# Moving one identity matrix, five small vector steps and one tile's first projections from a scan block into the tokenizer block before it

## The chip, the core and the metric

The kernel runs on one NeuronCore of a Trainium2 chip. The metric is device time in microseconds (us) for one launch. The kernel before the change takes 613.81 us (median of 3 runs, 613.57 to 614.54).

## What is computed

A small vision tower runs on x of shape (32, 64, 64, 64). First comes a tokenizer: the 64x64 pixels of an image become 256 tokens, each the mean of a 4x4 patch plus an attention over the patch's 16 pixels. Then a gated linear scan along the 256 tokens, with a residual. Then a tree-shaped feed-forward layer, in which each token walks down a binary tree of 255 nodes.

```python
h = tok(x)                                   # (32, 256, 64)
def attn(x):                                 # on layernorm(h)
    x_proj = x @ Wx + bx
    Bm, C = split(x @ Wbc + bbc)
    A_bar = exp(-softplus(x @ Wd + bd))      # the step product gives delta = x @ Wd
    u = (1.0 - A_bar) * Bm * x_proj
    h = scan(h_t = A_bar_t * h_(t-1) + u_t)
    return (C * h) @ Wy + by
h = h + attn(layernorm(h))
h = h + ffn(layernorm(h))                    # tree of depth 7, per token
```

## The kernel before, in words

Two images make one tile of 256 tokens on 128 partitions, so there are 16 tiles. The kernel has two blocks. A block gives every engine (PE for matmuls, DVE, ACT, POOL, and SP for DMA) one instruction stream that is written out by hand; semaphores order the engines among each other. At the end of a block all engines meet in a barrier before the next one begins.

**The tokenizer block** (`tokenizer`) runs a software pipeline over t = 0 to 19 with tiles in several stages at once. In its last three rounds the pipeline runs empty, and part of the next block's work already stands there, for the first scan tiles: PE has `centre_first`, `variance_first`, `delta_first`, `inputs_first` and `outputs_first`; ACT has a list of activations after its loop; DVE has `normalise_first`, `scan_first`, `delta_limit` and `bias_parts`. Tile 0's whole scan is made there, tile 1's norm and its step product (`delta_first(1)`), and tile 2's mean and variance. The last work of the block itself is that of tile 15: POOL's folds, PE's `out_mm(15)`, DVE's `finish(15)`. In DVE's last round, `bias_parts` (five short steps that round the tree's biases) stands between tile 0's scan and `finish(15)`.

**The second block** (`scan_and_route` and `mix_blocks`) has its steps per scan tile i = 2c + k in a fixed order that loops over c. The guard `live(c, k, first)` leaves out a step for those tiles that the tokenizer block has already made.

- PE: `project_y` (y @ Wy, then the identity matrix times h1 added in PSUM: the residual), `project_d` (the step product delta), `project_bx` (two projections, B and x), `project_c`, `centre3`, `spread3`, `score`, and two transposes.
- ACT: `delta_kept` (the Relu that floors delta), `delta_exp`, `soft_plus`, `decay_exp`, `complement` make A_bar and 1 - A_bar; `log_var2` and `recip_std2` end a norm; `residual` moves the sum to `h2`.
- DVE: `normalise2`, `gate` (waits for `project_bx`), `drive_in`, `scan` (two instructions, one per image), `gate_y` (releases the next `project_y`).
- POOL: 26 small constants one after the other (`step`, each waits for the one before), the first two of which make the identity matrix `ident` (L1185, L1186). PE's first `project_y` and the transposes wait for `CONST_LN` = 2 of them. SP waits for `CONST_ALL` = 12 of them, then fills a buffer in HBM and loads the tree's weights `wt`. Later POOL scatters the token rows to HBM by group, and the last stage (`mix_blocks`) reads them back group by group.

Scratch of the second block's first steps lies in the pixel buffer `x_px` (three slots of one tile each), which is why many operands are named `x_px` in the profile. The PSUM banks are s_proj (`b_p2`), s_delta (`b_d`), s_ln (`b_l2`, `b_l3`), s_logits and s_turn.

Of the kernel before, what the change touches and what calls it, by code (L numbers as in the profile page):

```python
# [24 lines left out]
P = 128  # L25
# [19 lines left out]
def front(nc, ctx, banks, x):  # L45

    f = {}
    for slot, parts in ((1, (("w_p", (4, N_ST), F32), ("w_d", (2, N_ST), F32), ("w_y", (C,), F32), ("b_p", (5,), F32), ("top_d", (1,), F32), ("top", (1,), F32),
                             ("eps", (1,), F32), ("part_above", (2,), F32), ("xn2", (2, TOK), F32), ("mag", (2 * TOK,), F32), ("decay", (2, 2 * TOK), F32),
                             ("om", (2, 2 * TOK), F32))),  # L50
                        (2, (("w1", (256,), F32), ("b1", (256,), F32), ("b1_rest", (256,), F32), ("b1_part", (2, 256), BF16),
                             ("b1_sum", (256,), BF16), ("sq2", (TOK,), F32), ("r2", (TOK,), F32), ("drive", (2 * TOK,), F32), ("states", (2 * TOK,), F32),
                             ("y", (2 * TOK,), F32))),
                        (0, (("lg", (2, 8, 256), F32),))):
# [16 lines left out]
    for n in ("zeroed loaded negated parts mask centred2 squared2 var2 ln2 rstd2 norm2 proj_bx proj_c proj_d "  # L71
              "below_top exp_delta softplus decayed one_minus gated driven scanned gated_y").split():
        f["is_" + n] = ctx.enter_context(nc.semaphore("r_" + n))
    return f
# [5 lines left out]
def half(b):  # L80
    return slice(C * b, C * b + C)


def tokenizer(nc, ctx, A, h1, avg, cen, x, f):
# [222 lines left out]
    def _(act):  # L307
# [183 lines left out]
        act.wait_ge(f["is_centred2"], 3)  # L491
        a.activation(sq2[:, :], b_l2[:, 0:TOK], ACT.Square).then_inc(f["is_squared2"], 1)

    @block.gpsimd
    def _(pool):
# [66 lines left out]
        def part_masks():  # L562
# [5 lines left out]
            for b in range(2):  # L568
                for k in range(2):
                    pool.wait_ge(mask, n)  # L570
                    g.affine_select(out=above[:, k:2], in_=above[:, k:2], compare_op=ALU.not_equal, fill=0.0, base=-C * b - k, pattern=[[0, 2 - k]], channel_multiplier=1).then_inc(mask, 1)
                    n += 1

        for t in range(TILES + 4):
# [12 lines left out]

    @block.vector
    def _(v):
# [168 lines left out]
        def normalise_first(i):  # L758

            v.wait_ge(f["is_rstd2"], i + 1)  # L760
            d.tensor_tensor(f["xn2"][:, i, :], b_l2[:, 0:TOK], f["r2"][:, :], ALU.mult).then_inc(f["is_norm2"], 1)

# [17 lines left out]
        for t in range(TILES + 4):  # L780
            first = t == TILES + 2
            qk_mul(t - 2, 5)
            va_mul(t - 3, 0)
            qk_mul(t - 2, 6)
            q_var(t - 1)
            qk_mul(t - 2, 7)
            va_mul(t - 3, 1)
            scale_scores(t - 2)
            q_scale(t - 1)
            if t - 5 <= LAST_EARLY:  # L790
                finish(t - 5)
# [24 lines left out]
            if t == TILES:  # L816
                zero_front()
            if first:
                normalise_first(1)
                scan_first()  # L820

    @block.tensor
    def _(pe):
# [139 lines left out]
        def delta_first(i):  # L963

            if i == 0:
                pe.wait_ge(f["is_loaded"], FRONT_LOADS)
            else:
                pe.wait_ge(f["is_below_top"], i)
            pe.wait_ge(f["is_norm2"], i + 1)
            for b in range(2):  # L970
                j = mm(b_d[:, TOK * b:TOK * b + TOK], f["w_d"][:, b, :], f["xn2"][:, i, :], start=True, stop=True)
            j.then_inc(f["is_proj_d"], 1)
# [10 lines left out]
        def outputs_first():  # L983

            pe.wait_ge(f["is_driven"], 1)
            for b in range(2):
                j = mm(b_p2[:, b, 0:TOK], f["w_p"][half(b), 2, :], f["xn2"][half(b), 0, :], start=True, stop=True)
            j.then_inc(f["is_proj_c"], 1)

        for t in range(TILES + 4):  # L990
# [52 lines left out]
            if t == 0:  # L1043
                repeat_average(4)
            spread(t - 2, 2)


# [23 lines left out]
def scan_and_route(nc, ctx, banks, A, h1, avg, cen, f, wt, gid, row0, ident, mixing, rows_d):  # L1071
# [9 lines left out]
    sq3, r3 = (sb(n, [P, TOK]) for n in ("sq3", "r3"))  # L1081
    xn3, h2 = (sb(n, [P, 2, TOK]) for n in ("xn3", "h2"))
    pay = sb("pay", [P, 2, QC, ROW])
# [28 lines left out]
    centred3, squared3, var3, ln3, rstd3, norm3 = (sem(n + "3") for n in "centred squared var ln rstd norm".split())  # L1112
    y_out, h2_ready = sem("y_out"), sem("h2_ready")
    h_rows, h_kept, x_rows, x_kept, logits, logits_kept = (sem(n) for n in "h_rows h_kept x_rows x_kept logits logits_kept".split())
# [61 lines left out]
    def _(pool):  # L1176
# [7 lines left out]

        step(g.memset(ident[:, :], 0.0))  # L1185
        step(g.affine_select(out=ident[:, :], in_=ident[:, :], compare_op=ALU.not_equal, fill=1.0, base=0, pattern=[[-1, P]], channel_multiplier=1))  # L1186
        step(g.memset(hot[:, QC, :], 0.0))
# [91 lines left out]
    def _(act):  # L1279
# [12 lines left out]
        def log_var2(c, k):  # L1292

            if not live(c, k, 2):
                return
            i = 2 * c + k
            act.wait_ge(var2, i + 1)
            if i > 0:
                act.wait_ge(norm2, i)
            a.activation(r2[:, :], b_l2[:, TOK:2 * TOK], ACT.Ln, bias=eps[:, :]).then_inc(ln2, 1)  # L1300

        def recip_std2(c, k):

            if not live(c, k, 2):
                return
# [3 lines left out]
        def delta_kept(c, k):  # L1309

            if not live(c, k, 1):
                return
# [6 lines left out]
        def delta_exp(c, k):  # L1319

            if not live(c, k, 1):
                return
# [3 lines left out]
        def soft_plus(c, k):  # L1326

            if not live(c, k, 1):
                return
# [3 lines left out]
        def decay_exp(c, k):  # L1333

            if not live(c, k, 1):
                return
# [6 lines left out]
        def complement(c, k):  # L1343

            if not live(c, k, 1):
                return
# [6 lines left out]
        def residual(c, k):  # L1353

            if not live(c):
                return
# [115 lines left out]
    def _(v):  # L1472
# [4 lines left out]
        def normalise2(c, k):  # L1477

            if not live(c, k, 2):
                return  # L1480
# [212 lines left out]
    def _(pe):  # L1693
# [18 lines left out]
        def project_bx(c, k):  # L1712

            if not live(c, k, 1):
                return
# [19 lines left out]
        def project_d(c, k):  # L1735

            if not live(c, k, 2):
                return
# [8 lines left out]
        def project_y(c, k):  # L1747

            if not live(c):
# [9 lines left out]
        def turn_h(c, k):  # L1759
# [4 lines left out]
            pe.wait_ge(h2_ready, i + 1)  # L1764
            if i == 0:
                pe.wait_ge(consts, CONST_LN)
            if k == 1:
# [396 lines left out]
def program(nc, A, out):  # L2164
    rows_d = nc.dram_tensor("rows_by_group", ((SPARE + 1) * BLK, ROW), F32, kind="Internal").ap()
    with ExitStack() as top:
# [7 lines left out]
        gid, row0 = (top.enter_context(nc.sbuf_tensor(n, [1, P], I32)) for n in ("gid", "row0"))  # L2174
        ident = top.enter_context(nc.sbuf_tensor("ident", [P, P], F32))
        mixing = [top.enter_context(nc.sbuf_tensor("m_" + n, shape, dt)) for n, shape, dt in
# [39 lines left out]
```

## Time and profile before

| | before |
|---|---|
| median of 3 runs | 613.81 us (613.57 to 614.54) |
| the profiled execution, its own time | 614.98 us |
| its span, first to last instruction | 613.2 us |
| PE, DVE, ACT, POOL busy | 94%, 86%, 75%, 74% |
| chain that ended last | PE 35%, POOL 4%, DVE 4%, issue 3%, SPq 1% of the span |
| granted TensorE clock, mean | 0.979 of full speed |
| end of the tokenizer block | about 318.5 us into the span |

The page cuts the span into 40 slices of 15.3 us, and each digit is a share in tenths (9 is 90% or more). PE is busy at 9 tenths nearly everywhere. The three slices from 291 to 337 us, around the end of the tokenizer block, are an exception: PE is busy at 7, 6 and 8 tenths, and the granted clock is at 8 tenths. These two lines of the page show it:

```profile
PE   7999999999999999999768999999869999999995
...
PEclk9999999999999999999888999999997999999999
```

"us" columns are times since the start of the span. In a timeline row the bracket at the end tells how long the engine had been idle before, and what released it. "PEclk" is the granted TensorE clock as a share of 2.4 GHz; 0.50 is 1.2 GHz.

### The profile page before, as it was taken

How to read it: one execution, taken by the hardware profiler on the slowest of the kernel's cores; microseconds unless marked ns; L12 is line 12 of the kernel's file. 1: busy time of each engine (PE TensorE's matmuls, PEld its weight loads, DVE VectorE, ACT ScalarE, POOL GpSimd, SP SyncE). 2: the span in 40 equal slices, each digit the busy share in tenths (PEclk: the TensorE clock that was granted, in tenths of full speed). 3: DMA queues.
4: the chain of work that ended last, by engine and by line, in shares of the span. 5: the costliest groups of instructions: out<-in, count | busy, mean ns of one | idle time of the engine just before them, and what ended most of it. 6: DMA issues, size and time to landing. Idle time of an engine off the chain costs nothing. (4 is left out here: it accounts for less than half of the span.)

```text
span 613.2 us, 16030 instructions
## 1 busy us (share of the span) xinstructions
PE 574.5 (94%) x5276; PEld 302.4 (49%) x5276; DVE 526.6 (86%) x1029; ACT 462.1 (75%) x968; POOL 454.0 (74%) x458
## 2 busy tenths in 40 slices
PE   7999999999999999999768999999869999999995
PEld 4322333333322332322235666666537888888884
DVE  3589999999999999999764899999988988988983
ACT  3998888888888888886245888888656777777772
POOL 6856998899988989866675057777777767667676
PEclk9999999999999999999888999999997999999999
DMA  7423333332233333000006992101123333223200
GB/s 273 164 122 139 139 138 138 138 110 74 94 138 138 139 138 136 22 1 12 5 0 199 206 167 65 53 35 40 40 72 105 81 84 86 72 68 75 68 19 1
DMA packets 49602, 58.19 MB, mean 95 GB/s; under 512 B 31932, under 2 KB 44836, under 8 KB 47544
## 3 DMA queue, kind: packets, MB, share of 16 engines
q1 hardware_dynamic: 44120, 49.23, 27.1%
q0 software_dynamic: 5120, 6.99, 3.4%
q10 hardware_dynamic: 288, 1.05, 0.4%
q8 instruction: 39, 0.64, 0.4%
q14 instruction: 35, 0.29, 0.2%
HBM read 50.19 MB, written 10.28 MB: 99 GB/s over the span
## 5 line engine op out<-in xcount | busy, mean ns | idle before, releaser
L845 PE MATMUL s_proj<-x_px,w_kv 64*64 64x512 f32 x256 | 130.4, 609 | 0.0
L841 PE MATMUL s_proj<-x_px,w_kv 64*64 64x512 f32 x256 | 129.3, 605 | 0.8 <-ACT v_sb L419 0.7
L2158 POOL DMA_INDIRECT out<-orow,m_rows x96 | 94.2, 981 | 42.0 <-issue 36.6
L1268 POOL DMA_INDIRECT rows_by_group<-r_pay,r_slot_i x64 | 73.6, 1151 | 32.2 <-DVE r_slot_i L1591 9.8
L509 POOL TENSOR_TENSOR half_px<-x_px 128x1024 f32<-128x1024 f32 x30 | 71.4, 2379 | 27.6 <-DMA x_px<-in_x 27.6
L530 POOL TENSOR_TENSOR pre<-va 128x1024 f32<-128x1024 f32 x32 | 76.2, 2381 | 19.5 <-DVE va L631 17.8
L615 DVE TENSOR_TENSOR qk<-s_proj,q 128x512 f32<-128x512 f32 x128 | 86.5, 677 | 3.8 <-ACT q L375 1.9
L631 DVE TENSOR_TENSOR va<-b_a,v_sb 128x1024 f32<-128x1024 f32 x62 | 75.6, 1220 | 7.9 <-PE b_a L875 7.9
L2127 PE MATMUL s_delta<-m_xsT,m_w_cur 128*64 128x128 f32 x1152 | 71.6, 274 | 0.0
L320 ACT ACTIVATE x_sq<-x_px 128x1024 f32<-128x1024 f32 x64 | 67.5, 1055 | 4.1 <-PE b_x L912 4.1
L872 PE MATMUL b_a<-a_sb,e_sw 64*64 64x512 f32 x124 | 64.2, 598 | 3.8 <-DVE a_sb L701 1.9
L844 PE MATMUL s_ln<-x_px,w_kv 64*64 64x512 f32 x128 | 67.0, 603 | 0.0
L843 PE MATMUL s_ln<-x_px,w_kv 64*64 64x512 f32 x128 | 67.0, 603 | 0.0
L2127 PEld LDWEIGHTS s_delta<-m_xsT,m_w_cur 128*64 128x64 f32 x1152 | 65.2, 138 | 0.0
L873 PE MATMUL b_a<-a_sb,e_sw 64*64 64x512 f32 x124 | 64.9, 604 | 0.0
L875 PE MATMUL b_a<-a_sb,e_sw 64*64 64x512 f32 x124 | 64.2, 598 | 0.0
L874 PE MATMUL b_a<-a_sb,e_sw 64*64 64x512 f32 x124 | 64.2, 598 | 0.0
L841 PEld LDWEIGHTS s_proj<-x_px,w_kv 64*64 64x64 f32 x256 | 30.2, 133 | 65.4 <-issue 38.0
L844 PE MATMUL s_delta<-x_px,w_kv 64*64 64x512 f32 (+1 forms) x128 | 60.4, 552 | 0.0
L843 PE MATMUL s_delta<-x_px,w_kv 64*64 64x512 f32 (+1 forms) x128 | 60.4, 552 | 0.0
L2077 ACT ACTIVATE m_w_cur<-wt 128x448 f32 x96 | 50.5, 570 | 1.2
L419 ACT ACTIVATE v_sb<-s_delta 128x512 f32<-128x512 f32 x64 | 38.1, 596 | 13.6 <-PE s_delta L853 7.0
(318 smaller groups left out, 1754.4 us busy)
## 6 DMA issues: line engine op xcount, KB each, us to landing
x_px<-in_x SPq DMA_DIRECT2D x15, 2048.0 KB, 7.6
m_rows<-rows_by_group SPq DMA_DIRECT2D x96, 72.0 KB, 1.9
wt<-in_w2T SPq DMA_DIRECT2D x8, 512.0 KB
rows_by_group<-rows_by_group SPq DMA_DIRECT2D x1, 2286.0 KB, 9.7
out<-orow,m_rows POOLq DMA_INDIRECT x96, 2.3
x_px<-in_x ACTq DMA_DIRECT2D x2, 512.0 KB, 5.9
x_px<-in_x SPq DMA_DIRECT2D x2, 512.0 KB, 7.0
rows_by_group<-r_pay,r_slot_i POOLq DMA_INDIRECT x64
```

Source lines behind the costliest of these rows:

```text
L320: a.activation(x_sq[:, 2 * part:2 * part + 2, :], x[:, t % NX, 1024 * part:1024 * part + 1024].rearrange("p (j n) -> p j n", n=CH), ACT.Sq ...
L509: g.tensor_tensor(half_px[:, s, :, :], v[:, s, 0:2, :], v[:, s, 2:4, :], ALU.add).then_inc(done["px_halved"], 1)
L530: g.tensor_tensor(p1, v[:, :, 0:2, :], v[:, :, 2:4, :], ALU.add).then_inc(done["halved"], 1)
L615: d.tensor_tensor(qk[:, slot(n), :].rearrange("p (h s w) -> p h s w", s=S, w=HW), b_k[n % 2][:, :].rearrange("p (h s w) -> p h s w", s=S, ...
L631: d.tensor_tensor(va[:, at:at + 3:2, :], spread_bank(t, i)[:, :, :], v_sb[:, t % 2, n:n + 2, :], ALU.mult).then_inc(done["va_ready"], 1)
L841: mm(b_k[i][HI, :], w_kv[LO, 0, :], px(t, j, LO), start=True, stop=True)
L843: mm(b_v[i][LO, cols], w_kv[LO, 1, :], px(t, j, LO)[:, cols], start=True, stop=True)
L844: mm(b_v[i][HI, cols], w_kv[HI, 1, :], px(t, j, HI)[:, cols], start=True, stop=True)
L845: mm(b_k[i][LO, :], w_kv[HI, 0, :], px(t, j, HI), start=True, stop=True).then_inc(done["kv_product"], 1)
L1268: g.indirect_dma_start(rows_d, bass.IndirectOffsetOnAxis(ap=slot_i[:, c % 2, k:k + 1], axis=0), pay[:, c % 2, k, :], None).then_inc(scatte ...
L2127: t = mm(ob[C * h:C * h + C, 0:P], w_cur[:, i + h, u, :], data, start=u == 0, stop=u == KT)
L2158: nc.gpsimd.indirect_dma_start(out_d, bass.IndirectOffsetOnAxis(ap=rows[:, i, ID0:ID0 + 1].bitcast(I32), axis=0), orow[:, i, :], None, bou ...
```

## The change

It touches the last round of the tokenizer block and the first round of the second block.

- The **identity matrix** moves from POOL's constants to POOL's tokenizer stream (`identity`, after `part_masks`), into scratch in `x_px`. The counters of the constants fall by two.
- **bias_parts** moves on DVE from just ahead of `finish(15)` to two rounds earlier, behind `normalise_first(0)`.
- ACT, after its loop: tile 1's Relu, Exp, Ln, decay and 1 - decay; tile 2's Ln and Exp of the norm; tile 0's `residual` (now to `h2` in `x_px`); tile 2's Relu (the floor).
- DVE, after `scan_first`: `normalise_first(2)`.
- PE, after its loop: `residual_first` (tile 0's first output and residual), `delta_first(2)` (tile 2's step product), `inputs_second` (tile 1's two projections).
- The same steps leave the second block: the third argument of `live` goes up by one or two.

```diff
             if t == TILES + 1:
                 part_masks()
+                identity()
...
+        def identity():
+            ident, made = f["ident"], f["is_ident"]
+            slot_free(pool, TILES - 2)
+            g.memset(ident[:, :], 0.0).then_inc(made, 1)
+            pool.wait_ge(made, 1)
+            g.affine_select(out=ident[:, :], in_=ident[:, :], compare_op=ALU.not_equal, fill=1.0, ...
...
         a.activation(sq2[:, :], b_l2[:, 0:TOK], ACT.Square).then_inc(f["is_squared2"], 1)
+        act.wait_ge(f["is_proj_d"], 2)
+        a.activation(mag[:, :], b_d[:, :], ACT.Relu, scale=-1.0, bias=f["top_d"][:, :]).then_inc(f["is_below_top"], 1)
...
+        act.wait_ge(f["is_var2"], 3)
+        act.wait_ge(f["is_norm2"], 2)
+        a.activation(r2[:, :], b_l2[:, TOK:2 * TOK], ACT.Ln, bias=eps2[:, :]).then_inc(f["is_ln2"], 1)
...
+        act.wait_ge(f["is_y_out"], 1)
+        a.activation(f["h2"][:, 0, :], b_p2[:, 0, TOK:2 * TOK], ACT.Identity, bias=b_p[:, 4:5]).then_inc(f["is_h2_ready"], 1)
+        act.wait_ge(f["is_proj_d"], 3)
+        a.activation(mag[:, :], b_d[:, :], ACT.Relu, scale=-1.0, bias=f["top_d"][:, :]).then_inc(f["is_below_top"], 1)
...
             va_mul(t - 3, 3)
-            if t == TILES + 3:
-                bias_parts()
             if t >= TILES + 2:
                 finish(t - 4)
...
                 delta_limit()
                 normalise_first(0)
+                bias_parts()
...
                 normalise_first(1)
                 scan_first()
+                normalise_first(2)
...
+        def residual_first():
+            pe.wait_ge(f["is_gated_y"], 1)
+            pe.wait_ge(f["is_ident"], 2)
+            for b in range(2):
+                mm(b_p2[half(b), 0, TOK:2 * TOK], f["w_y"][:, :], f["y"][:, TOK * b:TOK * b + TOK], start=True, stop=False)
+            mm(b_p2[:, 0, TOK:2 * TOK], f["ident"][:, :], h1[:, 0:TOK], start=False, stop=True).then_inc(f["is_y_out"], 1)
+        def inputs_second():
+            pe.wait_ge(f["is_norm2"], 2)
+            pe.wait_ge(f["is_h2_ready"], 1)
...
             spread(t - 2, 2)
+        residual_first()
+        delta_first(2)
+        inputs_second()
...
-    CONST_LN, CONST_ROUTE, CONST_ALL, CONST_TABLE, CONST_MIX = 2, 9, 12, 20, 26
+    CONST_ROUTE, CONST_ALL, CONST_TABLE, CONST_MIX = 7, 10, 18, 24
...
         def project_bx(c, k):
-            if not live(c, k, 1):
+            if not live(c, k, 2):
...
         def project_d(c, k):
-            if not live(c, k, 2):
+            if not live(c, k, 3):
...
         def project_y(c, k):
-            if not live(c):
+            if not live(c, k, 1):
                 return
             pe.wait_ge(gated_y, 2 * c + k + 1)
-            if 2 * c + k == 0:
-                pe.wait_ge(consts, CONST_LN)
```

On PE, around the branch out of the tokenizer block. Before, the block ends with `out_mm(15)` (b_x), and the first four rows behind the two branches are `project_y(0)`, its identity matmul, `project_d(2)` and `project_bx(1)`:

```order
L961 MATMUL s_ln<-x_px,avg 128x256
L946 MATMUL b_x<-pre,w_in 64x256
L947 MATMUL b_x<-pre,w_in 64x256
L2171 UNCONDITIONAL_BRANCH
L1692 UNCONDITIONAL_BRANCH
L1756 MATMUL s_proj<-x_px 64x256 x2
L1757 MATMUL s_proj<-h,ident 128x256
L1744 MATMUL s_delta<-x_px 128x256 x2
L1722 MATMUL s_proj<-x_px 128x256 x4
L1794 MATMUL s_ln<-r_h,cen 128x256
```

And in the changed kernel, the same place:

```order
L992 MATMUL s_ln<-x_px,avg 128x256
L977 MATMUL b_x<-pre,w_in 64x256
L978 MATMUL b_x<-pre,w_in 64x256
L1026 MATMUL s_proj<-x_px 64x256 x2
L1027 MATMUL s_proj<-h,x_px 128x256
L1002 MATMUL s_delta<-x_px 128x256 x2
L1035 MATMUL s_proj<-x_px 128x256 x4
L2216 UNCONDITIONAL_BRANCH
L1741 UNCONDITIONAL_BRANCH
L1839 MATMUL s_ln<-x_px,cen 128x256
```

The four rows have moved to this side of the branches; their order, and that of all else on PE, is the same.

On DVE, the end of the tokenizer block. Before, the five rows of `bias_parts` (CAST and SCALAR_TENSOR_TENSOR) stand ahead of `finish(15)` (h), and tile 2's `normalise2` is the first row of the second block:

```order
L778 SCALAR_TENSOR_TENSOR x_px<-s_proj,x_px 128x512
L748 CAST x_px<-x_px 128x256
L750 SCALAR_TENSOR_TENSOR x_px<-x_px 128x256
L752 CAST x_px<-x_px 128x256
L754 SCALAR_TENSOR_TENSOR x_px<-x_px 128x256
L756 CAST x_px<-x_px 128x256
L727 TENSOR_TENSOR h<-b_x,h 128x256
L2171 UNCONDITIONAL_BRANCH
L1471 UNCONDITIONAL_BRANCH
L1486 TENSOR_TENSOR x_px<-s_ln,x_px 128x256
L1495 SCALAR_TENSOR_TENSOR x_px<-s_proj,x_px 128x512
```

And in the changed kernel:

```order
L809 SCALAR_TENSOR_TENSOR x_px<-s_proj,x_px 128x512
L792 TENSOR_TENSOR x_px<-s_ln,x_px 128x256
L755 TENSOR_TENSOR h<-b_x,h 128x256
L2216 UNCONDITIONAL_BRANCH
L1520 UNCONDITIONAL_BRANCH
L1544 SCALAR_TENSOR_TENSOR x_px<-s_proj,x_px 128x512
```

The normalisation of tile 2 has come ahead of `finish(15)`, the five rows are gone from here, and tile 1's `gate` is the first DVE row of the second block.

## Rows read from the trace of the kernel before

**Rows 1.** The page's chain that ended last, by engine.

```profile
PE 35%; POOL 4%; DVE 4%; issue 3%; SPq 1%; DMA 0%; POOLq 0%; DVEq 0%; ACT 0%
```

**Rows 2.** The chain in order of time: start us, us, engine, tile, line.

```profile
319.62 1.12 PE s_proj L1756 x4
...
323.61 1.51 PE s_proj L1722 x8
...
325.14 0.76 DVE x_px L1495
...
330.73 0.63 PE s_proj L1757 x2
...
336.88 0.86 PE s_delta L1744 x4
...
342.45 1.06 PE s_proj L1722 x8
```

**Rows 3.** Timeline of PE, tokenizer's end and second block: start us, us.

```profile
295.52 0.64 PE L872 MATMUL b_a<-a_sb,e_sw 64*64 64x512 f32 x1 [1.85 <-DVE va L631]
...
311.83 0.59 PE L971 MATMUL s_delta<-x_px 128*128 128x256 f32 x2
...
313.20 0.70 PE L961 MATMUL s_ln<-x_px,avg 128*128 128x256 f32 x2
...
316.18 0.38 PE L947 MATMUL b_x<-pre,w_in 64*64 64x256 f32 x1
...
330.08 0.65 PE L1756 MATMUL s_proj<-x_px 128*64 128x256 f32 x4 [1.92 <-DVE x_px L1525]
```

**Rows 4.** Windows: PE, PEld, DVE, ACT, POOL busy, PEclk, DMA share, GB/s.

```profile
304.00:317.60 13.60, 9.75 (x56) 4.51 (x52) 10.94 (x15) 4.74 (x9) 10.60 (x8) 1.00 0.00 0
317.60:324.40 6.80, 4.78 (x14) 2.91 (x16) 1.25 (x4) 4.72 (x10) 4.51 (x16) 0.50 0.01 2
...
331.30:334.70 3.40, 3.40 (x15) 1.82 (x14) 0.42 (x1) 1.38 (x3) 0.76 (x3) 0.50 0.70 230
```

**Rows 5.** Timeline of DVE.

```profile
302.87 1.23 DVE L631 TENSOR_TENSOR va<-b_a,v_sb 128x1024 f32<-128x1024 f32 x1 [1.71 <-PE b_a L875]
...
315.48 0.75 DVE L778 SCALAR_TENSOR_TENSOR x_px<-s_proj,x_px 128x512 f32<-128x512 f32 x1
316.15 0.28 DVE L748 CAST x_px<-x_px 128x256 bf16<-128x256 f32 x1
...
318.04 0.42 DVE L727 TENSOR_TENSOR h<-b_x,h 128x256 f32<-128x256 f32 x1
...
326.71 2.52 DVE L1514 TENSOR_TENSOR_SCAN x_px<-x_px 128x256 f32<-128x256 f32 x2
...
361.42 1.27 DVE L1514 TENSOR_TENSOR_SCAN x_px<-x_px 128x256 f32<-128x256 f32 x2
```

**Rows 6.** Timeline of ACT, the scan's first tiles in the tokenizer block.

```profile
305.45 0.69 ACT L475 ACTIVATE x_px<-s_delta,x_px 128x512 f32<-128x512 f32 x1 [5.60 <-PE s_delta L971]
...
309.28 0.47 ACT L488 ACTIVATE x_px<-s_ln,x_px 128x256 f32<-128x256 f32 x1 [0.27 <-PE s_ln L961]
```

**Rows 7.** Timeline of POOL.

```profile
284.17 2.38 POOL L530 TENSOR_TENSOR pre<-va 128x1024 f32<-128x1024 f32 x1 [3.67 <-DVE va L631]
...
318.82 0.20 POOL L1185 MEMSET ident<- 128x128 f32 x1 [2.97 <-POOLq L2171]
...
321.81 1.80 POOL L1197 MEMSET wt<- 128x2048 f32 x1
...
326.56 3.37 POOL L1209 TENSOR_SCALAR_AFFINE_SELECT m_select<-m_select 128x768 bf16<-128x768 bf16 x3
...
360.81 0.96 POOL L1268 DMA_INDIRECT rows_by_group<-r_pay,r_slot_i  x1 [0.30 <-issue]
```

**Rows 8.** Timelines of SP's last weight loads and of ACT's first mixing step.

```profile
387.64 3.72 SPq L1137 DMA_DIRECT2D wt<-in_L_ffn_b2s  x5
```

```profile
457.63 0.22 ACT L2055 ACTIVATE m_path_w<-m_rows 128x24 f32<-128x24 f32 x1
```

More of the change, by code:

```diff
@@ L52, in front @@
                              ("b1_sum", (256,), BF16), ("sq2", (TOK,), F32), ("r2", (TOK,), F32), ("drive", (2 * TOK,), F32), ("states", (2 * TOK,), F32),
-                             ("y", (2 * TOK,), F32))),
+                             ("y", (2 * TOK,), F32), ("ident", (P,), F32), ("h2", (2, TOK), F32))),
                         (0, (("lg", (2, 8, 256), F32),))):
@@ L71, in front @@
     for n in ("zeroed loaded negated parts mask centred2 squared2 var2 ln2 rstd2 norm2 proj_bx proj_c proj_d "
-              "below_top exp_delta softplus decayed one_minus gated driven scanned gated_y").split():
+              "below_top exp_delta softplus decayed one_minus gated driven scanned gated_y y_out h2_ready ident").split():
         f["is_" + n] = ctx.enter_context(nc.semaphore("r_" + n))
@@ L492, in _ @@
         a.activation(sq2[:, :], b_l2[:, 0:TOK], ACT.Square).then_inc(f["is_squared2"], 1)
+        act.wait_ge(f["is_proj_d"], 2)
+        a.activation(mag[:, :], b_d[:, :], ACT.Relu, scale=-1.0, bias=f["top_d"][:, :]).then_inc(f["is_below_top"], 1)
+        act.wait_ge(f["is_below_top"], 2)
+        a.activation(mag[:, :], mag[:, :], ACT.Exp, scale=-1.0, bias=f["top"][:, :]).then_inc(f["is_exp_delta"], 1)
+        act.wait_ge(f["is_exp_delta"], 2)
+        a.activation(mag[:, :], mag[:, :], ACT.Ln, bias=1.0).then_inc(f["is_softplus"], 1)
+        act.wait_ge(f["is_var2"], 3)
+        act.wait_ge(f["is_norm2"], 2)
+        a.activation(r2[:, :], b_l2[:, TOK:2 * TOK], ACT.Ln, bias=eps2[:, :]).then_inc(f["is_ln2"], 1)
+        act.wait_ge(f["is_ln2"], 3)
+        a.activation(r2[:, :], r2[:, :], ACT.Exp, scale=-0.5).then_inc(f["is_rstd2"], 1)
+        act.wait_ge(f["is_softplus"], 2)
+        a.activation(f["decay"][:, 1, :], mag[:, :], ACT.Exp, scale=-1.0).then_inc(f["is_decayed"], 1)
+        act.wait_ge(f["is_decayed"], 2)
+        a.activation(f["om"][:, 1, :], f["decay"][:, 1, :], ACT.Identity, scale=-1.0, bias=1.0).then_inc(f["is_one_minus"], 1)
+        act.wait_ge(f["is_y_out"], 1)
+        a.activation(f["h2"][:, 0, :], b_p2[:, 0, TOK:2 * TOK], ACT.Identity, bias=b_p[:, 4:5]).then_inc(f["is_h2_ready"], 1)
+        act.wait_ge(f["is_proj_d"], 3)
+        a.activation(mag[:, :], b_d[:, :], ACT.Relu, scale=-1.0, bias=f["top_d"][:, :]).then_inc(f["is_below_top"], 1)
     @block.gpsimd
@@ L572, in part_masks @@
                     n += 1
+        def identity():
[3 more added lines that the diff above has]
+            pool.wait_ge(made, 1)
+            g.affine_select(out=ident[:, :], in_=ident[:, :], compare_op=ALU.not_equal, fill=1.0, base=0, pattern=[[-1, P]], channel_multiplier=1).then_inc(made, 1)
         for t in range(TILES + 4):
@@ L760, in normalise_first @@
             v.wait_ge(f["is_rstd2"], i + 1)
-            d.tensor_tensor(f["xn2"][:, i, :], b_l2[:, 0:TOK], f["r2"][:, :], ALU.mult).then_inc(f["is_norm2"], 1)
+            if i > 1:
+                v.wait_ge(f["is_proj_c"], i - 1)
+                v.wait_ge(f["is_proj_d"], i - 1)
+            d.tensor_tensor(f["xn2"][:, i % 2, :], b_l2[:, 0:TOK], f["r2"][:, :], ALU.mult).then_inc(f["is_norm2"], 1)
         def scan_first():
@@ L970, in delta_first @@
             for b in range(2):
-                j = mm(b_d[:, TOK * b:TOK * b + TOK], f["w_d"][:, b, :], f["xn2"][:, i, :], start=True, stop=True)
+                j = mm(b_d[:, TOK * b:TOK * b + TOK], f["w_d"][:, b, :], f["xn2"][:, i % 2, :], start=True, stop=True)
             j.then_inc(f["is_proj_d"], 1)
@@ L988, in outputs_first @@
             j.then_inc(f["is_proj_c"], 1)
+        def residual_first():
[7 more added lines that the diff above has]
+            pe.wait_ge(f["is_h2_ready"], 1)
+            for at, kind in ((0, 1), (TOK, 0)):
+                for b in range(2):
+                    j = mm(b_p2[:, b, at:at + TOK], f["w_p"][half(b), kind, :], f["xn2"][half(b), 1, :], start=True, stop=True)
+            j.then_inc(f["is_proj_bx"], 1)
         for t in range(TILES + 4):
@@ L1081, in scan_and_route @@
     sq3, r3 = (sb(n, [P, TOK]) for n in ("sq3", "r3"))
-    xn3, h2 = (sb(n, [P, 2, TOK]) for n in ("xn3", "h2"))
+    xn3, h2 = sb("xn3", [P, 2, TOK]), f["h2"]
     pay = sb("pay", [P, 2, QC, ROW])
@@ L1112, in scan_and_route @@
     centred3, squared3, var3, ln3, rstd3, norm3 = (sem(n + "3") for n in "centred squared var ln rstd norm".split())
-    y_out, h2_ready = sem("y_out"), sem("h2_ready")
+    y_out, h2_ready = f["is_y_out"], f["is_h2_ready"]
     h_rows, h_kept, x_rows, x_kept, logits, logits_kept = (sem(n) for n in "h_rows h_kept x_rows x_kept logits logits_kept".split())
@@ L1183, in step @@
             pool.wait_ge(consts, n[0])
-        step(g.memset(ident[:, :], 0.0))
-        step(g.affine_select(out=ident[:, :], in_=ident[:, :], compare_op=ALU.not_equal, fill=1.0, base=0, pattern=[[-1, P]], channel_multiplier=1))
         step(g.memset(hot[:, QC, :], 0.0))
@@ L1302, in recip_std2 @@
         def recip_std2(c, k):
-            if not live(c, k, 2):
+            if not live(c, k, 3):
                 return
@@ L1309, in delta_kept @@
         def delta_kept(c, k):
-            if not live(c, k, 1):
+            if not live(c, k, 3):
                 return
@@ L1319, in delta_exp @@
         def delta_exp(c, k):
-            if not live(c, k, 1):
+            if not live(c, k, 2):
                 return
@@ L1326, in soft_plus @@
         def soft_plus(c, k):
-            if not live(c, k, 1):
+            if not live(c, k, 2):
                 return
@@ L1333, in decay_exp @@
         def decay_exp(c, k):
-            if not live(c, k, 1):
+            if not live(c, k, 2):
                 return
@@ L1343, in complement @@
         def complement(c, k):
-            if not live(c, k, 1):
+            if not live(c, k, 2):
                 return
@@ L1477, in normalise2 @@
         def normalise2(c, k):
-            if not live(c, k, 2):
+            if not live(c, k, 3):
                 return
@@ L1712, in project_bx @@
         def project_bx(c, k):
-            if not live(c, k, 1):
+            if not live(c, k, 2):
                 return
@@ L1735, in project_d @@
         def project_d(c, k):
-            if not live(c, k, 2):
+            if not live(c, k, 3):
                 return
@@ L1747, in project_y @@
         def project_y(c, k):
-            if not live(c):
+            if not live(c, k, 1):
                 return
             pe.wait_ge(gated_y, 2 * c + k + 1)
-            if 2 * c + k == 0:
-                pe.wait_ge(consts, CONST_LN)
             i = 2 * c + k
@@ L1764, in turn_h @@
             pe.wait_ge(h2_ready, i + 1)
-            if i == 0:
-                pe.wait_ge(consts, CONST_LN)
             if k == 1:
@@ L2174, in program @@
         gid, row0 = (top.enter_context(nc.sbuf_tensor(n, [1, P], I32)) for n in ("gid", "row0"))
-        ident = top.enter_context(nc.sbuf_tensor("ident", [P, P], F32))
+        ident = f["ident"]
         mixing = [top.enter_context(nc.sbuf_tensor("m_" + n, shape, dt)) for n, shape, dt in
```

## The prediction

> **What bounds the kernel now.** I read the page first: the chain that ended last is PE for most of what it can name [rows 1], so time is to be had only where PE stands still or is slow. The windows show where: from 317.6 to 324.4 us, around the barrier between the blocks, PE's granted clock is 0.50 (1.2 GHz), and again from 331.3 to 334.7 [rows 4]. The chain in order of time tells what sets the end there [rows 2]: PE's first output, residual, step product and two projections from 319.62, back to back, until the last projection ends at 323.61 + 1.51 = 325.12; then DVE's gate at 325.14, which starts tile 1's scan. From 330.08 on, PE and DVE take turns to the end of the scan stage. So what the change does to the time is how much earlier that gate (L1495) starts, and what happens between it and 330.08.
>
> PE did not start the four steps at 319.62 because it was busy. Its last tokenizer matmul is `out_mm(15)`, over by 316.56 [rows 3]. DVE had tile 0's gated y ready at 315.48 + 0.75 = 316.23, but five bias steps from 316.15 on pushed `finish(15)` to 318.04 to 318.46 [rows 5]; then came the barrier, then two POOL instructions for the identity from 318.82 [rows 7].
>
> **The change part by part.** The four PE steps now follow `out_mm(15)` in the same block. They need the gated y (316.23), the end of `out_mm(15)` and the identity, so they start at about 316.5 instead of 319.62: **3.1 us earlier**.
>
> Their length was 5.5 us (319.62 to 325.12), nearly all at 1.2 GHz. The same steps at 2.4 GHz take 0.65 [rows 3], then 0.63, 0.86 and 1.06 [rows 2]: 3.2 us. The bounds are 5.5 and 3.2. PE stood still from 313.90 to 315.91 [rows 3] and from 316.56 to 319.62, and the clock fell at 317.6 [rows 4]. The second stop is gone. A single stop of about 2 us is an open case in this trace: after one of 1.85 us the clock stayed up (295.52), after one of 1.92 us it fell, at 331.3 (330.08) [rows 3, 4]. I take 3.2 because the work after 315.91 now goes on without a pause: **2.3 us shorter**, with 0 as the other bound.
>
> Then the barrier: DVE's gate used to start 0.02 us after the last projection, and now the block's end lies between them. Before, POOL started 0.36 us after DVE's last end (318.46 to 318.82) [rows 7]. **0.4 us lost.** The gate starts at 316.5 + 3.2 + 0.4 = 320.1 instead of 325.14: 5.0 us.
>
> What the four steps wait for on the way is hidden. Tile 1's step product ends at 311.83 + 0.59 = 312.42 [rows 3]. ACT's floor, Exp and Ln for tile 1 then take three times 0.69, 2.1 us, and tile 2's Ln and Exp two times 0.47, 0.9 us [rows 6]. So ACT is done at about 315.5, ahead of 316.23. DVE's norm of tile 2 (0.42 us, as `finish`, which has its shape [rows 5]) sits behind the gated y and ends at 316.7; PE needs it at 317.8. `finish(15)` behind it ends at 317.1 and is no longer last. The move of tile 0's output to `h2` (0.47 us on ACT [rows 6]) runs beside the step product. If this cover were gone, each would cost its own length, at most 0.5 us.
>
> The bias steps now start at about 301.2, in a DVE gap of 1.71 us ahead of 302.87 [rows 5]. They take 318.04 - 316.15 = 1.9 us, so 0.2 us sticks out; the DVE instructions behind wait for PE anyway, and I count nothing. The identity costs POOL at most 0.8 us (from 318.82 until PE, which waited for it, started at 319.62 [rows 2, 7]) in a gap of 3.67 us [rows 7]: nothing.
>
> SP's fill and weight loads wait for POOL's constants. These start at 320.1 instead of 318.82 and are two steps (0.8 us) shorter, so the loads begin some 0.5 us later, 2.8 if the clock stays low. The last load is issued by 391.4, the first mixing step runs at 457.63 [rows 8]: nothing.
>
> **The scan under POOL's constants.** Tile 1's scan is the longest DVE step between gate and 330.08: 2.52 us from 326.71 [rows 5], beside POOL's `affine_select`, which reads and writes a whole tile [rows 7]. Beside a POOL scatter it takes 1.27 (361.42) [rows 5, 7]. A busy POOL is thus not enough; what POOL does matters. Measured from 319.6, where POOL's constants go on behind the identity, the scan used to run at 7.1 to 9.6 us, under the selects. Now constants and gate start together, and the scan, 326.71 - 325.14 = 1.6 us behind the gate, runs at about 1.6 to 2.9 us, where POOL only writes: fills, and from 2.2 us on the 1.80 us memset of `wt` [rows 7]. No row shows a scan beside a memset; the bounds are 1.27 and 2.52. I take 1.27, since every slow row stands beside an instruction that reads a tile: **1.25 us won**. The Trainium skill ("SBUF — State Buffer", Who interferes with whom) says a VectorE instruction with two SBUF inputs contends with a GpSimd instruction that reads SBUF and not with one that only writes. By it the sum is the one below; if it did not hold for memsets, the sum is that of the first rival.
>
> Sum: 3.1 + 2.3 - 0.4 + 1.25 = 6.3 us. The profiled execution took 614.98 us around a span of 613.2, so it would take 608.7. It lies 1.2 us above the median of 613.81; set against the median the forecast is **607.5 us**. One thing is left out of the sum: the stretch at 1.2 GHz from 331.3 to 334.7. PE is busy all of it [rows 4], so at full clock it would take 1.7 us less. The stop ahead of it, 1.92 us, shrinks to about 0.7 with the shorter scan, but the next tile's scan would then come under POOL's selects for its first half (0.6 us). The 1.1 us may already be in the median and not in the profiled execution, so I keep it as an end of the forecast's range: 605.8 with the whole 1.7 us, and 609 with half of what (2) below takes away.
>
> **The rivals.** (1) Memsets slow the scan as selects do. For it: all that the trace shows on POOL in those microseconds is one kind of company. Against it: the scatter row. The 1.25 us fall away: 5.0 won, 608.8. (2) The clock falls all the same and PE does the four steps at 1.2 GHz. For it: the stop of 2.0 us up to 315.91 stays, and 330.08 shows a fall after such a stop. Against it: 295.52. The 2.3 us fall away: 4.0 won, 609.8; with (1) as well, 2.7 won, 611.1. (3) Nothing arrives at the end, because something that did not move sets the last stage. Against it: loads are done 66 us early [rows 8]. Time 613.8. (4) Slower: the restart after the branch. Before, POOL, ACT and PE stood waiting at the barrier, and only their restart (0.36 us) is shown. Now PE arrives last and goes straight through a branch. If it must first be supplied with code, its first matmul and all behind it wait. No row prices that; it decides against the change from 6.3 + 1.2 = 7.5 us on. At 8 us, a little past that point, 1.7 us are lost: 615.5. The Trainium skill ("Runtime: NRT & Kernel Launch", Instruction fetch mechanics) says that a taken branch whose target is outside the pages at hand stalls for a fetch; it gives no duration, and the trace shows none after this branch.
>
> **How the numbers follow.** Forecast 0.41, (1) 0.20, (2) with or without (1) 0.29, (3) 0.07, (4) 0.03. A measurement of this kernel can tell about 0.2%, 1.2 us. The forecast, (1) and (2) are all faster by more than that: 0.90. (3) is the same: 0.07. (4) is slower: 0.03. The range goes from the forecast's low end, 605.8, to (2) with (1), 611.2; what lies outside is (3), (4) and a few per cent on the low side.
>
> **What would show it.** In the profile after: the four PE steps start at about 316.5, with a granted clock of 1.00 and a length near 3.2 (if (2): 0.50 and 5.5); the first DVE row of the second block is a gate at about 320; the scan behind it takes about 1.3 (if (1): 2.5); the wait of PE ahead of tile 1's output is below 1 us; the table loads start within 3 us of where they did, and the mixing stage starts 5 to 7 us earlier. A block end later than 323, or a mixing stage that does not move, would make the forecast wrong.

## The result and the profile after

| | before | after |
|---|---|---|
| median of 6 runs | 613.69 us (612.52 to 614.87) | 610.28 us (609.03 to 611.4) |
| the profiled execution: time, span | 614.98, 613.2 us | 610.55, 608.8 us |
| mean granted TensorE clock | 0.979 | 0.983 |

The ratio is 0.9952, with an interval of 0.9931 to 0.9973: the change is **faster, by 3.4 us** by the medians and by 2.9 us by the ratio. The forecast was 607.5 us, 6.3 us gained. The direction holds and the time lies inside the range, but only about half of the gain arrived.

The page of the changed kernel, its chain by engine and two lines of its 40 slices:

```profile
PE   6899999999999999999769999999869999999995
...
PEclk9999999999999999999999999999988999999998
...
PE 36%; DVE 5%; issue 3%; POOL 3%; ACT 0%; POOLq 0%; DVEq 0%; ACTq 0%
```

The three slices around the block's end had clock digits of 8, now 9; PE is busy at 7, 6 and 9 tenths there instead of 7, 6 and 8. Where the missing 3 us went is seen on PE's timeline (start us, us, and in the bracket the idle time ahead and its releaser):

```profile
307.58 0.64 PE L903 MATMUL b_a<-a_sb,e_sw 64*64 64x512 f32 x1 [1.62 <-DVE va L659]
...
318.73 0.69 PE L977 MATMUL b_x<-pre,w_in 64*64 64x256 f32 x1 [2.53 <-POOL pre L579]
...
319.78 1.12 PE L1026 MATMUL s_proj<-x_px 128*64 128x256 f32 x4
320.83 1.22 PE L1027 MATMUL s_proj<-h,x_px 128*128 128x256 f32 x2
321.84 1.17 PE L1002 MATMUL s_delta<-x_px 128*128 128x256 f32 x4
322.94 1.13 PE L1035 MATMUL s_proj<-x_px 64*128 64x256 f32 x8
324.53 0.67 PE L1839 MATMUL s_ln<-x_px,cen 128*128 128x256 f32 x2 [0.46 <-PEq L2216]
...
328.30 0.65 PE L1803 MATMUL s_proj<-x_px 128*64 128x256 f32 x4 [0.66 <-DVE x_px L1574]
```

`out_mm(15)`, the work that the four moved steps follow, starts at 318.73. Before, it started at 315.91:

```profile
315.91 0.43 PE L946 MATMUL b_x<-pre,w_in 64*64 64x256 f32 x1 [2.01 <-POOL pre L560]
```

Tile 15 itself came late. DVE's timeline tells why; the first five rows are `bias_parts`, which stood in the tokenizer block before the change too and only moved within it:

```profile
301.56 1.17 DVE L776 CAST x_px<-x_px 128x256 bf16<-128x256 f32 x1
302.76 1.44 DVE L778 SCALAR_TENSOR_TENSOR x_px<-x_px 128x256 f32<-128x256 bf16 x1
304.23 1.01 DVE L780 CAST x_px<-x_px 128x256 bf16<-128x256 f32 x1
305.28 0.79 DVE L782 SCALAR_TENSOR_TENSOR x_px<-x_px 128x256 f32<-128x256 bf16 x1
306.10 0.29 DVE L784 CAST x_px<-x_px 128x256 bf16<-128x256 f32 x1
306.31 1.22 DVE L659 TENSOR_TENSOR va<-b_a,v_sb 128x1024 f32<-128x1024 f32 x1
...
319.89 0.43 DVE L755 TENSOR_TENSOR h<-b_x,h 128x256 f32<-128x256 f32 x1 [1.62 <-PE b_x L978]
324.61 0.75 DVE L1544 SCALAR_TENSOR_TENSOR x_px<-s_proj,x_px 128x512 f32<-128x512 f32 x1 [4.29 <-PEq L2216]
...
326.18 1.27 DVE L1563 TENSOR_TENSOR_SCAN x_px<-x_px 128x256 f32<-128x256 f32 x2
```

The five bias steps take 301.56 to 306.39, **4.8 us**; before, they took 1.9 (316.15 to 318.04, [rows 5]). Behind them `va`, tile 15's product of attention and value, starts at 306.31 instead of 302.87 [rows 5]. POOL's timeline, in the same microseconds (the folds are those of tile 14) and at the start of the second block:

```profile
300.23 2.35 POOL L549 TENSOR_TENSOR pre<-va 128x1024 f32<-128x1024 f32 x1 [3.45 <-DVE va L659]
302.65 1.26 POOL L560 TENSOR_TENSOR pre<-pre 128x512 f32<-128x512 f32 x1
304.00 1.10 POOL L570 TENSOR_TENSOR pre<-pre 128x512 f32<-128x512 f32 x1
305.18 0.61 POOL L579 TENSOR_TENSOR pre<-pre 128x256 f32<-128x256 f32 x1
308.74 2.37 POOL L549 TENSOR_TENSOR pre<-va 128x1024 f32<-128x1024 f32 x1 [2.95 <-DVE va L659]
...
324.49 0.12 POOL L1236 MEMSET r_hot<- 128x32 bf16 x1 [5.82 <-POOLq L2216]
...
326.75 1.80 POOL L1246 MEMSET wt<- 128x2048 f32 x1
```

In the kernel before, the first of these folds stood 0.49 us earlier, so this trace runs that much behind already ahead of the bias steps:

```profile
299.74 2.35 POOL L530 TENSOR_TENSOR pre<-va 128x1024 f32<-128x1024 f32 x1 [3.44 <-DVE va L631]
```

Each of the first four bias steps ends right behind the POOL fold that runs beside it: 302.73 against 302.58, 304.20 against 303.91, 305.24 against 305.10, 306.07 against 305.79. When the folds are over, the fifth takes 0.29 us, as CASTs did before ([rows 5]: 0.28). Then everybody waits for the late `va`: PE 1.62 us at 307.58, POOL 2.95 at 308.74.

The clock, in the windows of the same kernel (PE, PEld, DVE, ACT, POOL busy, PEclk, DMA share, GB/s):

```profile
318.70:322.00 3.30, 3.27 (x11) 1.58 (x12) 0.43 (x1) 0.15 (x1) 0.00 (x0) 0.50 0.00 0
322.00:324.50 2.50, 2.07 (x13) 1.24 (x11) 0.00 (x0) 1.16 (x2) 0.01 (x1) 0.98 0.00 0
331.30:334.70 3.40, 3.40 (x19) 2.50 (x18) 1.93 (x4) 2.38 (x7) 2.90 (x5) 1.00 0.93 344
```

PE's stop of 2.53 us was followed by 3.3 us at 1.2 GHz, so the four steps took 4.3 us (319.78 to 324.07). The second slow stretch of before, 331.3 to 334.7 [rows 4], is gone. The mixing stage on ACT starts 3.0 us earlier than at 457.63 [rows 8]:

```profile
454.61 0.22 ACT L2100 ACTIVATE m_path_w<-m_rows 128x24 f32<-128x24 f32 x1
```

The two profiled spans differ by 4.4 us. What lies behind the 3.0 arises in the last stage, 155.6 us long before and 154.2 after, and was not followed further.

### The profile page after: what moved, and what is told of

It is laid out like the page before. It is cut to its first block and busy times, and to the rows that moved or that the text cites. A ratio compares the mean times of both kernels' runs of the same rounds, so it can differ in the third digit from the quotient of the medians.

```text
span 608.8 us, 16030 instructions
## 1 busy us (share of the span) xinstructions
PE 570.6 (94%) x5276; PEld 299.5 (49%) x5276; DVE 527.1 (87%) x1029; ACT 462.8 (76%) x968; POOL 453.2 (74%) x458
```

## The experiments

The theory: the bias steps, moved beside POOL's folds, wait for those folds, and hold up tile 15 and with it the block's end. The rivals: the clock that falls anyway (2 of the prediction), and that the moved steps were never worth what the sum says.

**The bias steps last.** The changed kernel, with `bias_parts` behind `finish(15)`.

```diff
                 normalise_first(0)
-                bias_parts()
...
             if t >= TILES + 2:
                 finish(t - 4)
+            if t == TILES + 3:
+                bias_parts()
```

> The changed kernel with bias_parts behind finish(15), at the end of DVE's stream in the tokenizer block. Theory (the five bias steps, put beside POOL's folds, stretch from 1.9 to 4.8 us, hold tile 15's first va product by 3 us and all of tile 15 behind it): out_mm(15) starts 2.3 us earlier than in the changed kernel, near 316, the five steps take 1.9 to 2.1 us again, and the time is 610.3 - 2.3 = 608.0. Rival (tile 15 is late for another reason, such as the clock at 1.2 GHz from 301.7 to 305, and the bias steps lie beside it): out_mm(15) stays near 318.7 and the time at 610.3.

Measured: **607.68 us** (607.03 to 610.67), ratio 0.9905 (0.9875 to 0.9935). PE's and DVE's timelines:

```profile
316.64 0.43 PE L978 MATMUL b_x<-pre,w_in 64*64 64x256 f32 x1 [2.01 <-POOL pre L579]
...
317.22 0.65 PE L1027 MATMUL s_proj<-x_px 128*64 128x256 f32 x4
...
319.30 1.13 PE L1036 MATMUL s_proj<-x_px 64*128 64x256 f32 x8
```

```profile
317.68 0.28 DVE L776 CAST x_px<-x_px 128x256 bf16<-128x256 f32 x1
...
319.37 0.29 DVE L784 CAST x_px<-x_px 128x256 bf16<-128x256 f32 x1
320.97 0.75 DVE L1545 SCALAR_TENSOR_TENSOR x_px<-s_proj,x_px 128x512 f32<-128x512 f32 x1 [1.31 <-PEq L2217]
```

The steps take 2.0 us and end ahead of the barrier, `out_mm(15)` is 2.1 us earlier than in the changed kernel, the four PE steps take 3.2 us (317.22 to 320.43), and the gate stands at 320.97 instead of 324.61. For `out_mm(15)` the theory holds. Of the 3.6 us at the gate 2.1 are tile 15's; the other 1.5 come from the clock, which stayed at 1.00 in this profile, but not in another one of this kernel (below). That the time is the forecast's within 0.2 us is in part chance: the second slow stretch, which the sum left out, is gone here as well.

**The early bias steps alone.** The kernel before, with nothing but `bias_parts` moved to where the change puts it.

```diff
             va_mul(t - 3, 3)
-            if t == TILES + 3:
-                bias_parts()
...
                 normalise_first(0)
+                bias_parts()
```

> The kernel before, with only bias_parts moved to behind normalise_first(0). Theory: the five steps take 4.5 to 5 us there, out_mm(15) moves from 315.9 to about 318.3, finish(15) ends near 319.3 instead of 318.46, so the time is 0.8 us above before: 614.5. Rival (the bias steps are hidden there, as predicted): finish(15) ends at 317.0 instead of 318.46 and the time is 1.4 us below before: 612.3.

Measured: 615.88 us (614.62 to 617.78), ratio 1.0027 (1.001 to 1.0044): slower by 1.7 us. The five steps take 1.16, 1.44, 1.01, 0.79 and 0.29 us, nearly the changed kernel's numbers, `out_mm(15)` starts at 318.90, `finish(15)` at 319.60 and the gate at 326.85:

```profile
326.85 0.75 DVE L1494 SCALAR_TENSOR_TENSOR x_px<-s_proj,x_px 128x512 f32<-128x512 f32 x1 [3.97 <-PE s_proj L1721]
```

The gate was at 325.14 before [rows 2], 1.7 us earlier, but this trace is 0.66 us behind already ahead of the bias steps (POOL's fold starts at 300.40 instead of 299.74). So the gate is some 1.0 us late, near the 0.8 expected; the interval of the time, 0.6 to 2.7 us, holds it, and where the rest of the 1.7 arises is open. This one edit has a price of its own, whatever else moves.

**POOL only writes.** The changed kernel, with POOL's last four folds of tile 14 made memsets into the same tiles. It leaves out half of the attention sum of tile 14.

```diff
+            if t == TILES - 2 and e == 1:
+                g.memset(pre1[:, :], 0.0).then_inc(done["halved"], 1)
+                return
             g.tensor_tensor(p1, v[:, :, 0:2, :], v[:, :, 2:4, :], ALU.add).then_inc(done["halved"], 1)
```

(and the same in the three folds behind it).

> The changed kernel, in which POOL's last four folds of tile 14 (the ones beside the bias steps) are memsets of the same results: POOL then only writes there. It leaves out half of the attention sum of tile 14. If the bias steps are stretched because both they and POOL read SBUF, the CAST and the step with two operands that run beside the memsets take 0.28 and 0.48 us as they did in the kernel before, the five take about 2 us, and the time is that of the kernel with the bias steps last, 607 to 608. If any POOL work stretches them, or the place in DVE's stream does, the steps beside the memsets stay at about 1 us and more.

Measured: 609.36 us (606.19 to 610.3), ratio 0.9926 (0.9899 to 0.9954). DVE, then POOL:

```profile
301.27 0.33 DVE L788 CAST x_px<-x_px 128x256 bf16<-128x256 f32 x1
301.63 0.48 DVE L790 SCALAR_TENSOR_TENSOR x_px<-x_px 128x256 f32<-128x256 bf16 x1
302.15 0.42 DVE L792 CAST x_px<-x_px 128x256 bf16<-128x256 f32 x1
302.61 0.48 DVE L794 SCALAR_TENSOR_TENSOR x_px<-x_px 128x256 f32<-128x256 bf16 x1
303.13 0.29 DVE L796 CAST x_px<-x_px 128x256 bf16<-128x256 f32 x1
303.34 1.22 DVE L671 TENSOR_TENSOR va<-b_a,v_sb 128x1024 f32<-128x1024 f32 x1
```

```profile
300.93 0.53 POOL L564 MEMSET pre<- 128x512 f32 x1
301.51 0.55 POOL L577 MEMSET pre<- 128x512 f32 x1
302.12 0.31 POOL L589 MEMSET pre<- 128x256 f32 x1
```

The place in DVE's stream is the same and the steps take 2.1 us (301.27 to 303.42): it is what POOL does that stretches them. The step with two operands runs beside a memset in its full 0.48. The CASTs don't: each ends 0.14 us behind the memset beside it (301.60 against 301.46, 302.57 against 302.43), and only because those memsets are short does it cost little. So the expectation's reason, that both sides read, is right for one kind of step and too narrow for the CAST. The time missed its 607 to 608: in this kernel's profile `out_mm(15)` is early (316.16), but the clock is 0.50 from 316 to 322, the four PE steps take 5.8 us, and the gate is at 323.58. So this run shows what stretches the steps, and not what that is worth in time.

**Only the way cleared.** The kernel before, with the identity early and the bias steps in the second block, where DVE waits for the gate; no PE step moves.

```diff
+                identity()
...
-            if t == TILES + 3:
-                bias_parts()
...
             normalise2(c + 2, 0)
+            if c == -1:
+                bias_parts()
```

> The kernel before with two edits alone: the identity matrix is made in the tokenizer block, and the five bias steps move into DVE's second block, behind tile 2's norm, where DVE waits for the gate. No PE step, no ACT step and no norm moves. If it is tile 15's finish, held up by the bias steps, and then the identity that made PE stand still, the block ends about 2 us earlier and PE's first output starts at about 317.4 in place of 319.62. With the clock up (the second stop shrinks to under 1 us) the four steps take 3.2 us, the gate is at about 320.6 and tile 1's scan stands ahead of POOL's selects (1.3): 2.2 + 2.3 + 1.25, some 608.3 us. With the clock down the gate is at 322.9 and the scan falls under the selects (2.5): 611.5 to 612. The rival, that the gain comes from moving the PE steps ahead of the barrier, expects less than 1 us: 613 to 614.

Measured: 611.99 us (610.43 to 614.82), ratio 0.9982 (0.9963 to 1.0001). PE, DVE and POOL:

```profile
317.19 1.12 PE L1763 MATMUL s_proj<-x_px 128*64 128x256 f32 x4 [1.02 <-PEq L2176]
...
323.56 0.73 PE L1799 MATMUL s_ln<-r_h,cen 128*128 128x256 f32 x2
```

```profile
319.41 1.79 DVE L1472 CAST x_px<-x_px 128x256 bf16<-128x256 f32 x1
...
325.26 2.49 DVE L1519 TENSOR_TENSOR_SCAN x_px<-x_px 128x256 f32<-128x256 f32 x2
```

```profile
319.25 1.80 POOL L1188 MEMSET wt<- 128x2048 f32 x1
```

PE starts at 317.19 as expected, but at 1.2 GHz: the four steps take 6.4 us, and the scan falls under the selects (2.49). That is the low case of the expectation. Clearing the way for the block's end brought 1.1 us by the medians, with an interval that reaches past 1, so that it is not clear of nothing; with the moved steps behind it, as in the first experiment, it was about 6. The CAST shows the same rule as above, on a long memset: 0.28 us of work takes 1.79 and ends 0.15 behind it (321.20 against 321.05).

**The selects first.** The first experiment's kernel, with `m_select`'s memset and its three selects ahead of POOL's other constants.

```diff
+        step(g.memset(select[:, :, :], 0.0))
+        for k in range(PARTS):
+            step(g.affine_select(out=select[:, :, :], in_=select[:, :, :], ...
         step(g.memset(hot[:, QC, :], 0.0))
```

> Kernel a_bias_last with POOL's constants in another order: the memset and the three selects of m_select come first, so that they stand beside tile 1's scan. Theory (what POOL reads decides): the scan takes 2.3 to 2.6 us instead of 1.27, tile 1's output starts 1.1 to 1.3 us later behind its gate, and the time is 1.2 us above a_bias_last, 609.2, or up to 1.5 more if the clock falls in the longer stop of PE. Rival (the scan was long before for another reason, such as running first): 1.27 us, and the time of a_bias_last.

Measured: 609.56 us (608.67 to 611.91), ratio 0.992 (0.9894 to 0.9947). DVE and POOL:

```profile
325.19 1.92 DVE L1564 TENSOR_TENSOR_SCAN x_px<-x_px 128x256 f32<-128x256 f32 x2
```

```profile
324.38 3.42 POOL L1240 TENSOR_SCALAR_AFFINE_SELECT m_select<-m_select 128x768 bf16<-128x768 bf16 x3
```

Under the selects the scan takes 1.92 us, beside the memset 1.27: the selects slow it, though by half of what was expected. Of the 1.9 us in the time this is 0.65. The rest is not the scan's: in this profile the four PE steps also ran at a low clock in part (4.2 us), and PE waited 0.49 us at 329.73 for `r_one`, a constant that the edit puts behind the selects. The ranges of the two kernels overlap (the first experiment's is 607.03 to 610.67), so the time alone does not show it; the length of the scan does.

**PE kept at work.** The first experiment's kernel, with six filler matmuls (whose result nobody reads) in the stop ahead of `out_mm(15)`, and then with six more in the stop of 1.93 us ahead of tile 15's first `spread`.

```diff
                 variance_first(2)
+                repeat_average(6)
```

```diff
                 variance_first(0)
+                pe.wait_ge(done["qk_ready"], NCH * TILES)
+                for _ in range(6):
+                    mm(b_p2[:, 0, 0:P], avg[:, :], avg[:, :], start=True, stop=True)
```

> Kernel a_bias_last with six idle 128x128 matmuls on PE behind variance_first(2), into a bank that nobody reads any more, to fill the stop of 2 us ahead of out_mm(15). Theory (the clock falls because of that stop): the granted clock is 1.00 through the moved PE steps, which take 3.2 instead of 4.3 us, and the time is 1.1 us below a_bias_last, about 606.9. Rival (the clock falls all the same, or a_bias_last has it up already): the time of a_bias_last, within 0.5 us; if the six matmuls run into out_mm(15), up to 0.5 us above it.

> The kernel with the bias steps last and the six filler matmuls ahead of out_mm(15), with six more in PE's stop ahead of spread(15, 0), at about 299.5 to 301. If it is that stop that lets the clock fall, the granted clock between 302.5 and 306 is 1.00 in place of 0.50, the matmuls there take about 1.7 us less, and as DVE's va and POOL's folds of tile 15 wait for them the block ends 1 to 1.7 us earlier: 605.4 to 606.2 us. If tile 15 hangs on DVE there and not on PE, the clock is up and the time stays at 607.

Measured: 607.06 us (606.8 to 608.26), ratio 0.9884 (0.9856 to 0.9911), and **605.64 us** (605.35 to 607.18), ratio 0.9882 (0.9852 to 0.9911). In the second profile the granted clock of 303 to 306 us is 1.00, with one set of fillers it was 0.50. The ratios, each to the kernel before on its own chip, don't tell the two apart, so four kernels ran once more on one chip:

> The changed kernel again, on one chip with the three that follow, so that they can be set against each other. 3 us under the kernel before (ratio 0.995), PE's out_mm(15) near 318.7.

> The bias steps last, again: 2.6 to 3 us under the changed kernel, with executions in two groups some 2.5 us apart if the clock falls ahead of out_mm(15) in some of them.

> The bias steps last and the six filler matmuls ahead of out_mm(15), again: the lower group of the kernel without fillers alone, so 0 to 1 us under its median and a spread under 1.5 us.

> With the second six fillers, again: DVE's first gate of the second block stood 0.8 us earlier in the profile, measured from tile 2's first norm; if that arrives at the end the median is 0.8 us (up to 1.4) under the kernel with six fillers, if POOL's folds or the last stage take it back, none.

| on one chip | median | range | ratio |
|---|---|---|---|
| before | 614.66 us | 610.97 to 615.47 | |
| the changed kernel | 611.91 | 610.89 to 614.82 | 0.9971 (0.9953 to 0.9988) |
| bias steps last | 607.78 | 606.36 to 608.33 | 0.9889 (0.987 to 0.9908) |
| and six fillers | 607.26 | 606.14 to 608.67 | 0.9882 (0.9861 to 0.9903) |
| and six more | 605.79 | 605.48 to 606.04 | 0.9864 (0.9841 to 0.9886) |

The early bias steps cost the changed kernel 4.1 us here, more than the 2.6 to 3 expected. The profiles tell it apart from the clock in the four steps, which take 4.85 us in both kernels (319.88 to 324.73 and 316.32 to 321.17), most of it at 1.2 GHz. `out_mm(15)` stands 3.56 us apart, in the changed kernel and with the bias steps last:

```profile
319.31 0.43 PE L977 MATMUL b_x<-pre,w_in 64*64 64x256 f32 x1 [2.02 <-POOL pre L579]
```

```profile
315.75 0.43 PE L978 MATMUL b_x<-pre,w_in 64*64 64x256 f32 x1 [2.00 <-POOL pre L579]
```

The gates stand as far apart, 325.27 and 321.71. In the changed kernel the granted clock was also down to 0.50 from 308 to 310 here, in tile 15's own work, behind PE's stop of 1.75 us for the late `va`; in its first profile it was not. The two groups of times that were expected of the kernel with the bias steps last did not show. The first fillers are worth 0.5 us, within the spread. The second ones are worth 1.5 us, where 0.8 to 1.4 were expected, and the ranges do not overlap: in these profiles the gate stands at 319.62 against 320.47, with the same start of tile 0's variance (298.31). 0.85 us of the 1.5 are seen at the gate; the rest was not followed. The last kernel is the fastest that ran, 8.9 us below the one before here and 7.5 on the other chip.

## Why the prediction was wrong

**The step that failed** is the one on the bias steps: "so 0.2 us sticks out; the DVE instructions behind wait for PE anyway, and I count nothing." It took 1.9 us, measured beside an idle POOL, into a place where POOL folds. There they take 4.8 us, some 3 us stick out of the gap (306.31 against 302.87, less the 0.49 that the trace is behind by), and the first instruction behind them is the one that tile 15 hangs on. The sum held `out_mm(15)` where it was (over by 316.56 [rows 3]); it starts 2.8 us later than there (318.73 against 315.91), or 2.3 us with the same 0.49 taken off. The first two experiments show it from both sides: the one edit alone costs 1.7 us, and without it the change reaches 607.68 us. On one chip, with the four PE steps equally long, tile 15 is 3.56 us late by it.

The section that would have priced it was cited in the prediction, for another instruction. The Trainium skill ("SBUF — State Buffer", Who interferes with whom) says that a cast can run in a mode that uses the port pair VectorE shares with GpSimd, and that whichever of the two issues first then holds the pair for its whole instruction while the other waits. The trace agrees: each CAST that was stretched ends 0.14 to 0.16 us behind the POOL instruction that it overlaps, fold or memset. The steps with two SBUF operands end some 0.3 us behind a fold and keep their 0.48 us beside a memset, which is what the sentence that the prediction did use says of two inputs.

The other terms, one by one:

- **PE's four steps start earlier (3.1 us).** Right but for the late tile 15: they follow `out_mm(15)` without a pause, at 319.78; with the bias steps last at 317.22.
- **They run at full clock (2.3 us).** Half. After a stop of 2.53 us rival (2) came true in part: 3.3 us at 1.2 GHz, 4.3 us for the four steps instead of 3.2. That the longer stop did it is not shown: with the early bias steps alone `out_mm(15)` ran at full clock (0.65 us) after a stop of 2.52 us, and after stops of 2.0 us the steps took 3.2 and 4.85 us (bias steps last, two profiles), 4.2 (the selects first) and 5.8 (POOL only writes). With fillers they took 3.2 in all four profiles. The prediction called such stops an open case from two of them; its trace held a third, 1.93 us up to 300.82, with 0.50 from 301 to 303, and so spoke more for (2) than it counted.
- **The barrier (0.4 us).** Nearly right: PE's last step ends at 324.07, its next starts at 324.53, DVE's gate at 324.61, 0.5 us. Of rival (4), a late supply of code behind the branch, nothing is seen.
- **The scan (1.25 us).** Right: 1.27 us, most of it beside the memset of `wt`, instead of 2.52. Rival (1) is out.
- **The second slow stretch (0 to 1.7 us, left out of the sum).** It went: the stop ahead of it is 0.66 us instead of 1.92 [rows 3], and 331.3 to 334.7 runs at 1.00. This gave back part of what the bias steps took: tile 1's output starts 1.8 us earlier than before (328.30 against 330.08) and the mixing stage 3.0, so some 1.2. Without it, by an estimate from this trace, the terms of the sum gave 2.3 us (1.8 and the 0.49), about 611.5, just above the range. That the time lies inside is thus owed to a term outside the sum.
- **Counted at nothing: identity, ACT, SP.** Right as far as the chain shows: the PE steps run back to back, and the mixing stage came 3.0 us earlier. Rival (3) is out. SP's loads of `wt` begin 4.2 us later (330.98 against 326.79), not 0.5 to 2.8; it did no harm that the trace shows, as the last is issued by 398.55, 56 us ahead of the mixing stage.

By the trace, the gate is 4.5 us later than the 320.1 of the forecast. The parts, rounded, are 0.5 by the trace's own offset, 2.3 by tile 15, 1.1 by the clock in the four steps and 0.4 by it in `out_mm(15)` (over at 319.84, 1.1 us instead of 0.65), 0.1 by the barrier.

## What to carry to other kernels

A duration belongs to the company in which it was measured: before a small VectorE step is moved into a gap, read what GpSimd does in that gap, and count a cast as lasting until the end of the GpSimd instruction beside it. Ask of the first instruction behind the gap whether the end of the stage hangs on it; here it did, and three microseconds of waiting there cost more than two at the old place. Short stops of PE are worth filling where the next work is on the chain: six idle matmuls in a stop of 1.9 us brought 1.5 us.

## What the runs showed of the hardware

- A CAST of 128x256 took 0.28 us alone, 0.42 beside a memset of 0.31 us, 1.17 beside a fold of 2.35 and 1.79 beside a memset of 1.80 us; its end followed POOL's by 0.14 to 0.16 us each time that it was stretched. A step with two SBUF operands took 0.48 alone and beside a memset, up to 1.44 beside a fold. Two scans took 1.27 us beside a memset, 1.92 to 2.52 under selects.
- After one and the same stop of PE ahead of `out_mm(15)`, 2.0 us, the granted clock stayed at 1.00 throughout in one profile (bias steps last), was 1.00 and then 0.50 for 318 to 320 in another of the same kernel, was 0.50 for 318 to 321 in a third (the selects first), and for the following 6 us in a fourth (POOL only writes). After one of 2.52 us (the early bias steps alone) it was 1.00 from 318 to 319. With fillers, which left stops of 0.67 to 1.48 us, it stayed at 1.00. What decides it is not settled by these runs.
- In the changed kernel, the way from PE's last matmul of one block to its first of the next took 0.46 us with the barrier and two branches.
